# Graph network on one core: the transposing DMA load of the bf16 adjacency in the last stage becomes a plain load and transposes on TensorE

### Which function is being tuned?

```python
# x (4096, 256), adj (4096, 4096) of zeros and ones, all f32
h = jnp.maximum(_layernorm(x), 0.0)
x = x + gat_layers(h, adj, W_stack)        # two layers: softmax(Wh @ Ws.T) * adj @ Wh
h = jnp.maximum(_layernorm(x), 0.0)
# the last stage, where the change acts:
deg  = jnp.sum(adj, axis=1)
dinv = (deg + 1.0) ** (-0.5)
aug  = dinv[:, None] * (adj + jnp.eye(n)) * dinv[None, :]
x = x + jax.nn.relu(aug @ h @ weight)
```

### What does the change do?

Transposes of the bf16 adjacency move from the DMA load to TensorE.

The load of a tile is now one plain DMA of 4 x 128 x 1024 bf16 values, rows on the partitions. TensorE transposes each piece by eight 128x128 transposes in bf16 with a bf16 identity, into one of the two `TURN_BANKS` seen as bf16, one piece ahead of the matmuls that use it. ScalarE copies from there to `pt`, where it read `adj_bf_t` in SBUF before. The next load into a buffer waits for the transposes of that tile and not for the copies. GpSimd makes the bf16 identity at the start. SyncE's unrolled loop becomes a hardware loop, and ScalarE's two forms of the loop over tiles become one function.

```diff
-        adj_bf_t = sb("adj_bf_t", [P, 2, TILES, P], bf16, conv_scope)
+        adj_bf_tile = sb("adj_bf_tile", [P, 2, PIECES, AW], bf16, conv_scope)
...
+        TURN_BF = [b[:, :].bitcast(bf16) for b in TURN_BANKS]
...
 # SyncE
             def load_bf_tile(t, par):
-                for q in range(PIECES):
-                    sp.dma_start_transpose(adj_bf_t[:, par, q * AW // P:(q + 1) * AW // P, :],
-                                           adj_bf_dram[q, t * P:(t + 1) * P, :]).then_inc(adj_bf_landed[par], 16)
+                sp.dma_start(adj_bf_tile[:, par, :, :], adj_bf_dram[:, ds(t * P, P), :].rearrange("q p n -> p q n")
+                             ).then_inc(adj_bf_landed[par], 16)
...
             def conv_exact():
-                for t in range(TILES - PAIR):
-
-                    sp.wait_ge(bf_copied, t * PIECES + PIECES)
-                    load_bf_tile(t + PAIR, t % 2)
+                with sp.Fori(0, TILES // 2 - 1) as t2:
+                    for par in range(2):
+
+                        sp.wait_ge(bf_turned, (t2 * 2 + par) * PIECES + PIECES)
+                        load_bf_tile(t2 * 2 + par + PAIR, par)
...
 # GpSimd
+            pool.wait_ge(ident_ready, 1)
+            pool.tensor_copy(ident_bf[:], ident[:]).then_inc(ident_bf_ready, 1)
...
 # ScalarE
-            def copy_bf(t, par, q):
-
-                if not (first(t) and q < 2):
-                    act.wait_ge(accumulated, CONV * CHUNKS + (t * PIECES + q - 1) * CPP)
+            def copy_bf(t, q):
+
+                act.wait_ge(bf_turned, t * PIECES + q + 1)
+
                 act.copy(pt[:, q % 2].rearrange("p a n -> p (a n)"),
-                         adj_bf_t[:, par, q * AW // P:(q + 1) * AW // P, :].rearrange("p k n -> p (k n)")
-                         ).then_inc(bf_copied, 1)
-
-            def exact_step(t, par, t2, before):
-                act.wait_ge(adj_bf_landed[par], (t2 + 1) * (16 * PIECES))
+                         TURN_BF[q % 2]).then_inc(bf_copied, 1)
+
+            def exact_step(t, par, more, before):
                 for q in range(PIECES):
-                    copy_bf(t, par, q)
-                    if q == 2 and before:
+                    if q < PIECES - 1:
+                        copy_bf(t, q + 1)
+                    elif more:
+                        copy_bf(t + 1, 0)
+                    if q == 1 and before:
                         store_out(t - 1, 1 - par)
...
             def conv_exact():
-                for par in range(2):
-                    exact_step(par, par, 0, par == 1)
-                with act.Fori(1, TILES // 2) as t2:
-                    for par in range(2):
-                        exact_step(t2 * 2 + par, par, t2, True)
-                store_out(TILES - 1, 1)
+                copy_bf(0, 0)
+                over_tiles(exact_step)
...
 # TensorE
+            def turn_bf(par, q):
+
+                for j in range(AW // P):
+                    ins = pe.transpose(TURN_BF[q % 2][:, j * P:(j + 1) * P],
+                                       adj_bf_tile[:, par, q, j * P:(j + 1) * P], ident_bf[:])
+                ins.then_inc(bf_turned, 1)
+
...
             def exact_step(t, par, t2, more):
                 for q in range(PIECES):
+                    if q < PIECES - 1:
+                        turn_bf(par, q + 1)
+                    elif more:
+                        pe.wait_ge(adj_bf_landed[1 - par], (t2 + par + 1) * 16)
+                        turn_bf(1 - par, 0)
                     multiply_bf(t, par, q)
...
             def conv_exact():
+                pe.wait_ge(ident_bf_ready, 1)
+                pe.wait_ge(adj_bf_landed[0], 16)
                 pe.wait_ge(conv_proj_lo, 2 * CHUNKS)
+                turn_bf(0, 0)
                 over_tiles(exact_step)
```

More of the change, by code:

```diff
@@ L87, in gnn_kernel @@
         ident = sb("ident", [P, P], f32)
+        ident_bf = sb("ident_bf", [P, P], bf16)
         inexact = sb("inexact", [P, TILES * PIECES], f32)
@@ L155, in gnn_kernel @@
         SCORE_BANKS, TURN_BANKS, ACC_BANKS = bank[0:4], bank[4:6], bank[6:8]
+        TURN_BF = [b[:, :].bitcast(bf16) for b in TURN_BANKS]
         HT_BANKS, WH_BANKS, WS_BANKS, NAT_BANKS = bank[0:2], bank[2:4], bank[4:6], bank[6:8]
         G_BANKS = bank[2:4], bank[4:6]
-        ident_zeroed, ident_ready = sem("ident_zeroed"), sem("ident_ready")
+        ident_zeroed, ident_ready, ident_bf_ready = sem("ident_zeroed"), sem("ident_ready"), sem("ident_bf_ready")
         x_landed = [sem(f"x_landed{g}") for g in range(GROUPS)]
@@ L168, in gnn_kernel @@
         adj_bf_landed = [sem(f"adj_bf_landed{p}") for p in range(2)]
-        bf_copied = sem("bf_copied")
+        bf_turned, bf_copied = sem("bf_turned"), sem("bf_copied")
         radicand_ready, root_ready, ln_step = sem("radicand_ready"), sem("root_ready"), sem("ln_step")
@@ L670, in general_step, with over_tiles @@
                         store_out(t - 1, 1 - par)
-            def conv_exact():
-                for par in range(2):
-                    exact_step(par, par, 0, par == 1)
-                with act.Fori(1, TILES // 2) as t2:
-                    for par in range(2):
-                        exact_step(t2 * 2 + par, par, t2, True)
-                store_out(TILES - 1, 1)
+            def over_tiles(step):
+                for par in range(2):
+                    step(par, par, True, par == 1)
+                with act.Fori(1, TILES // 2 - 1) as t2:
+                    for par in range(2):
+                        step(t2 * 2 + par, par, True, True)
+                for par in range(2):
+                    step(TILES - PAIR + par, par, par == 0, True)
+                store_out(TILES - 1, 1)
+            def conv_exact():
+                copy_bf(0, 0)
+                over_tiles(exact_step)
             def conv_general():
                 turned_hi(CONV * CHUNKS, 0)
[L682 to L689, removed]
+                over_tiles(general_step)
             by_adjacency(act, conv_exact, conv_general)
```

### Where does the old version spend its time?

One profiled execution on the slowest core, in us unless ns is written; L12 is line 12 of the kernel. 1 busy time (PEld: TensorE's weight loads), 2 busy tenths in 40 slices (PEclk: granted clock), 3 DMA queues, 4 the chain that ended last, 5 costly groups with the idle time before them and its releaser, 6 DMA issues.

```text
span 2104.3 us, 37163 instructions
## 1 busy us (share of the span) xinstructions
PE 2030.8 (97%) x11136; PEld 1731.1 (82%) x11136; DVE 1261.7 (60%) x2683; ACT 1061.7 (50%) x2163; POOL 733.6 (35%) x555
## 2 busy tenths in 40 slices
PE   2999999999999999989999999999999999799999
PEld 2788888888888888867888888888888888688887
DVE  5666666666666666656666666666666666532222
ACT  3644445444444444446444444445444445565554
POOL 5144444444444444420444444444444444200000
PEclk9999999999999999999999999999999999899999
DMA  6844444444444444448444444444444444738885
GB/s 200 248 128 134 130 130 134 135 135 130 130 130 135 134 130 130 125 131 234 125 130 130 133 136 135 130 130 130 134 134 131 130 130 125 195 68 162 163 164 123
DMA packets 294550, 295.38 MB, mean 140 GB/s; under 512 B 148592, under 2 KB 235888, under 8 KB 294512
## 3 DMA queue, kind: packets, MB, share of 16 engines
q1 hardware_dynamic: 269552, 269.81, 45.4%
q10 hardware_dynamic: 24096, 22.03, 3.2%
q0 software_dynamic: 864, 3.15, 0.4%
HBM read 185.86 MB, written 75.50 MB: 124 GB/s over the span
## 4 chain that ended last, share of the span: by engine, by line
PE 91%; DMA 3%; DVE 2%; SPq 1%; ACT 1%; issue 1%; ACTq 0%; DVEq 0%
PE bank L998 22%; PE bank L223 12%; PE bank L221 12%; PE bank L222 12%; PE bank L1002 11%; PE bank L981 10%; PE bank L1164 9%; DMA hch<-h_dram 2%; DMA adj_bf_t<-adj_bf_dram 1%; SPq L373 1%; SPq L290 1%; DVE stats L743 1%; PE bank L1015 0%; PE bank L1126 0%; ACT pt L654 0%
## 5 line engine op out<-in xcount | busy, mean ns | idle before, releaser
L447 POOL TENSOR_TENSOR S<-S,adj_ring 128x512 f32<-128x512 f32 x512 | 696.8, 1361 | 1057.3 <-ACT S L538 1057.3
L998 PE MATMUL bank<-wh,pt 128*128 128x512 f32 x2048 | 744.3, 395 | 0.0
L483 ACT CAST pt<-bank 128x512 fp32r<-128x512 f32 x512 | 300.2, 586 | 818.0 <-PE bank L981 817.9
L1002 PE MATMUL bank<-wh,pt 128*128 128x256 f32 x2048 | 599.8, 298 | 3.7 <-DVE pt L758 3.5
L808 DVE TENSOR_SCALAR_CACHE_REDUCE S<-bank 128x512 f32<-128x512 f32 x512 | 351.7, 687 | 388.4 <-PE bank L223 383.9
L758 DVE TENSOR_TENSOR pt<-bank,pt 128x512 fp32r<-128x512 f32 x512 | 352.6, 689 | 148.5 <-ACT pt L483 148.5
L998 PEld LDWEIGHTS bank<-wh,pt 128*128 128x128 f32 x2048 | 385.5, 188 | 63.7
L223 PE MATMUL bank<-ws_hi,wht 128*128 128x512 f32 x1024 | 399.9, 390 | 0.0
L222 PE MATMUL bank<-ws_lo,wht 128*128 128x512 f32 x1024 | 398.4, 389 | 0.0
L221 PE MATMUL bank<-ws_hi,wht 128*128 128x512 f32 x1024 | 398.1, 389 | 0.0
L1002 PEld LDWEIGHTS bank<-wh,pt 128*128 128x128 f32 x2048 | 387.0, 189 | 7.8 <-DVE pt L758 5.2
(11 more groups left out here) (90 smaller groups left out, 1139.1 us busy)
## 6 DMA issues: line engine op xcount, KB each, us to landing
adj_ring<-in_adj_dram SPq DMA_DIRECT2D x256, 512.0 KB, 4.1
adj_bf_dram<-adj_bf SPq DMA_DIRECT2D x128, 256.0 KB, 3.5
wht<-wht_dram SPq DMA_DIRECT2D x64, 256.0 KB, 3.4
hch<-h_dram SPq DMA_DIRECT2D x16, 512.0 KB, 4.7
wht_dram<-wt_hi SPq DMA_DIRECT2D x32, 256.0 KB, 2.7
wht_dram<-wt_lo SPq DMA_DIRECT2D x32, 256.0 KB, 3.5
h_res<-h_dram SPq DMA_DIRECT2D x64, 128.0 KB, 3.2
x_in<-in_x_dram SPq DMA_DIRECT2D x64, 128.0 KB, 3.6
```

The costliest lines, as they stand in the source:

```text
L447: pool.tensor_tensor(s, s, adj_ring[:, q, part * CW:(part + 1) * CW], ALU.mult).then_inc(masked, 1)
L483: act.copy(pt_hi[:, par, :], TURN_BANKS[par][:, :]).then_inc(pt_hi_ready, 1)
L998: ins = pe.matmul(ACC_BANKS[par][:, :], pt_hi[:, b, col], wh[:, k, :, :].rearrange("p a d -> p (a d)"), start=k == 0, stop=k == TILES - 1)
L1002: ins = pe.matmul(ACC_BANKS[par][:, 0:D], pt_lo[:, b, col], wh_hi[:, k, :], start=False, stop=False)
```

### What were the times without the change?

| | |
|---|---|
| median of 3 runs | 2106.11 us (2105.93 to 2107.03) |
| the profiled execution's own time | 2106.11 us |
| its span, first to last instruction | 2104.3 us |
| granted TensorE clock, mean share | 0.992 |
| TensorE matmul busy | 2030.8 us (97%) |
| TensorE weight load busy | 1731.1 us (82%) |
| VectorE busy | 1261.7 us (60%) |
| ScalarE busy | 1061.7 us (50%) |
| share of TensorE in the chain that ended last | 91% |
| DMA busy share, mean of the slices | 4 to 8 tenths |

### Did it help?

Change in run time: +3.3%.

The changed kernel takes 2174.81 us (median of 4 runs, 2172.73 to 2176.22) against 2106.02 us before on the same chip (4 runs, 2103.79 to 2107.03). The ratio is 1.0327, 95% interval 1.0312 to 1.0342: slower by 68.8 us. The profiled execution has a span of 2171.8 us, 67.5 us more than before.

What follows compares the result with a forecast made beforehand. The prediction took TensorE to bound the last stage, with the added transposes on its path: 2106 us before, minus 2 for the loads, plus 67 for transposes and switches, plus 1 at the start, gives 2172 us, range 2160 to 2194 us.

Steps and rivals of the forecast that it cites:

- What bounds the stage: Last stage: TensorE is the bound, its 1024 matmuls busy for 233.7 us and idle 2.6 us; ScalarE's copies mostly wait for it.
- What the loads give back: Last stage: removing the DMA transposes gives back at most TensorE's 2.6 us of idle time; 2 us taken off in the sum.
- The price of a transpose: TensorE, last stage: one bf16 pass, 0.056 to 0.065 us each, 0.45 to 0.52 us for a piece of eight.
- The switch: TensorE, behind each group of transposes: first wide weight load finds only a short transpose to hide under, 0.05 us allowed.
- The start of the stage: Start of the last stage: transposes, copy, matmuls in a row where it had only the copy, about 1 us more.
- transposes would fill time already lost between matmuls: TensorE, last stage: strongest way to not slower, the end stays near 2104 us; chance of same 0.02.
- bf16 costs as much as f32: TensorE's added transposes: if bf16 ones cost as much as f32, the time is about 2220 us; no separate chance given.

### Why was the prediction right?

**Main cause.** The change puts 1024 bf16 transposes on TensorE, the engine that already bounded the last stage, and takes away DMA work for which TensorE had hardly waited (0.6 us in the stage). Each piece of eight wide matmuls became 0.55 us longer (2.36 us instead of 1.81 us), which is 69 us for the 126 pieces that have transposes right ahead of them; measured were 68.8 us (2106.02 to 2174.81 us). That the two agree so closely is in part luck: in the profiled executions the start of the stage became 1.2 us longer and a fall of the granted clock took 1.6 us, while 2.1 us of waits went and the stages ahead, for a reason that is not settled, were 2.5 us shorter, which makes the 67.5 us by which the two spans differ. With these transposes alone, added to the kernel before and read by nobody, it took 2171.84 us beside 2104.96 us. With the plain load alone, and no transposes on TensorE, it took 2104.64 us, no change. So the loss is TensorE's own time, and the two parts of the change don't help each other.

**What bounds the stage: right.** The prediction read from the profile that TensorE was busy for 233.7 us of the last 240 us and idle for 2.6 us, while ScalarE's copies mostly waited for it. The 13.6 us that the copies waited for the transposing loads looked like a price of those loads; removing them moved nothing that the timing could tell from noise (0.3 us, interval from 2.7 us faster to 1.3 us slower).

**What the loads give back: right as a bound, wrong in its parts.** The prediction put the gain at no more than the 2.6 us of idle time and took off 2 us. Of the 2.6 us, 2.0 us stood once ahead of the first wide matmul, and they did not go: the changed kernel idles there for 1.5 us until `wh` is written and for 0.7 us until the first copy is done. Only the later waits, 0.6 us of idle time, went. They had cost about 2.1 us, as the first matmul behind a wait is 0.34 us and not 0.227 us ahead of the next, so the 2 us of the sum came near by another way than the prediction gave.

**The price of a transpose: right, from a neighbour.** The prediction took the f32 transposes of the same kernel (four in 0.44 us) and halved them: 0.056 to 0.065 us each in bf16. Between one and eight transposes in a group the period grew by 0.41 us, 0.059 us for each. In the trace eight transposes take 0.62 us, the last one's own record of 0.22 us included, so their starts are 0.057 us apart. The Trainium skill, in "TensorE: Matmul & The Clock Gate", section "Wait — 56ns, not 53.3ns?", has 55 to 56 ns start to start for bf16 matmuls of 128 columns once the clock is up; the trace agrees, here for transposes. The mean of one record, 220 ns, would have been the wrong number, 225 us in all: the records overlap.

**The switch: allowed for, but too small.** The prediction allowed 0.05 us for the first weight load behind each group. The wide matmuls that follow a group of eight transposes take 1.93 us instead of 1.81 us, 0.12 us more. Part of it is given back inside the 0.43 us ahead of them, which is less than eight times 0.059 us, so that 0.08 us remains by the two sizes of group. The whole came to 0.55 us for a piece where 0.50 to 0.57 us had been said. That it is a cost of the switch is shown in two ways: a single transpose already lengthened the eight wide matmuls to 1.91 us, and with two pieces in a turn (sixteen and sixteen) the added time was paid once for sixteen (0.13 us), and the kernel took 2166.49 us. It does not come from ScalarE reading the banks in PSUM beside the matmuls, as it stayed when nobody read them. Most of it stands at one place, between the first and the second wide matmul behind a group:

```profile
1870.12 0.70 PE L1176 MATMUL bank<-wh,pt 128*128 128x512 f32 x2
```

The two take 0.70 us, the second's own record is 0.39 us, so they start 0.31 us apart and not 0.227 us. Behind a single transpose it is 0.32 us, behind sixteen 0.31 us. Whether the weight load or something else inside TensorE takes it, no run here tells apart.

**The start of the stage: right.** Transposes, copy, matmuls in a row where there was only the copy were put at 1 us more. From the projection's last matmul (1860.33 us) to the first wide one (1863.81 us) it is 3.48 us in the profile after, and 2.28 us in the one before (1862.87 to 1865.15 us), 1.2 us more. But these 1.2 us hold the first two groups of transposes, which are also among the 128 pieces of the sum, so the sum has about 1 us twice.

**The ways in which it might have ended otherwise.** That transposes would fill time already lost between matmuls did not happen: the 44.4 us in which the weight loads stood idle are no free time of the array, and with one transpose per piece a piece was already 0.14 us longer and the kernel 20.5 us slower. That bf16 costs as much as f32, about 2220 us, did not happen either: 0.057 us apart against 0.11 us for the f32 ones of the same kernel.

**What the loads cost.** The transposing loads held the DMA engines far longer for the same data. From 1864 us to the end, the first line is of before (240 us) and the second of the changed kernel (307 us); the columns are queue, packets, MB and share of 16 engines' time:

```profile
q1 hardware_dynamic: 126720, 31.47, 69.1%
```

```profile
q1 hardware_dynamic: 15840, 31.46, 30.5%
```

The Trainium skill, in "Advanced Engine Details and Errata", section "X-Bar Transpose (TRN2)", calls transposing DMAs as fast as regular ones. Here the same 31.5 MB took 69.1% of 240 us, 166 us, by the transposing loads and 30.5% of 307 us, 94 us, by the plain ones; the outputs go by another queue and are in neither. The measurement decides. It cost the kernel before little: at one of the four places where TensorE waited for it, a load took 8.8 us from its first issue to its landing against the 7.3 us of a tile's matmuls, and TensorE idled for 0.18 us. A plain load of a tile landed in 5.3 us.

### What carries over to other kernels?

Before work moves from DMA to an engine, ask which of the two sets the end of that stage. Waits for a transfer that end on an engine which itself waits for the bound engine are slack, as long as the bound engine itself idles little. When small matmuls or transposes are put between wide ones on a bound TensorE, count each by its spacing (here 0.059 us for 128 bf16 columns, not the 0.220 us of its record) and add 0.07 to 0.08 us for each switch back to the wide fp32r ones; where they must be there, gather them into larger groups, which gave back about 6 us here.

### What did the runs show of the hardware that was not expected?

The granted clock fell at the start of the last stage in some of the profiled executions, of which there is one for each kernel, and not in others, once with the same idle time ahead of it. In the changed kernel TensorE had been idle for 1.5 us and 0.7 us, and the stretches of 2 us from 1864 us have (PE, PEld, DVE, ACT, POOL busy, then the granted clock, DMA share, GB/s):

```profile
1864.00:1866.00 2.00, 2.00 (x5) 1.55 (x6) 0.00 (x0) 0.67 (x1) 0.00 (x0) 0.50 0.00 0
1866.00:1868.00 2.00, 2.00 (x13) 1.35 (x12) 0.00 (x0) 0.01 (x1) 0.00 (x0) 0.67 0.00 0
1868.00:1870.00 2.00, 2.00 (x14) 1.48 (x14) 0.00 (x0) 1.00 (x1) 0.00 (x0) 1.00 0.00 0
```

A share of 0.50 is 1.2 GHz: the first eight wide matmuls took 3.68 us, where the later ones take 2.09 us by the same kind of record, so about 1.6 us were lost. Before, TensorE had been idle for 2.0 us and kept the full 2.4 GHz; with the plain load alone it had also been idle for 2.0 us and the clock fell. The same stretch of both, before first:

```profile
1866.00:1868.00 2.00, 2.00 (x10) 1.65 (x9) 0.00 (x0) 0.75 (x2) 0.00 (x0) 1.00 0.00 0
```

```profile
1866.00:1868.00 2.00, 2.00 (x6) 1.57 (x6) 0.00 (x0) 0.46 (x1) 0.00 (x0) 0.52 0.00 0
```

So the length of the idle time alone does not decide. Of the four kernels with transposes, the two that idled for 1.5 us only kept the full clock, and the two that idled for another 0.7 or 1.0 us right behind a group of transposes fell to 0.50. Whether the change makes the fall likelier, one profile of each does not show. From 1872 to 2160 us the granted clock is 1.00 with all the transposes in the mix. The Trainium skill, in "TensorE: Matmul & The Clock Gate", section "Part 4: PE-mode transpose", says that the full clock does not engage for transposes. Among wide matmuls, as here, the granted clock shows no loss; whether transposes by themselves would hold it, no run here shows.
